# Samples multiplied in pairs in two column groups of TensorE's array, and a tenth table selected by matmul

## The diff under test

`product` no longer multiplies four samples in one matmul but makes two matmuls of two samples each, 52 columns against 52, from every second column. The first writes partitions 0 to 51 of the result, the second partitions 64 to 115, so they lie in two column groups of the array. A PSUM bank then holds eight quads in place of four, and a chunk has 8 banks in place of 16. `copy_z` moves 116 partitions, `rows_of` finds a sample's rows, and z takes half the space. The tenth smallest table (1250 rows, 10 blocks) moves from the gathered ones to the selected ones: 88 blocks in place of 78, 17 gathered tables in place of 18. The ring of one-hot sets has 5 places in place of 6, the ids of the selected tables are loaded in two pieces of five in place of three pieces of three, and in the first chunk the second piece is loaded after the last turn.

```diff
--- before.py
+++ after.py
@@ -28,7 +28,7 @@
 NF = 27
 ROWS = [125000, 12500, 1250, 1250, 12500, 12500, 12500, 1250, 1250, 12500, 1250, 1250, 1250, 12500,
         1000, 12500, 1250, 12500, 1000, 1250, 1000, 1250, 1000, 1000, 1250, 1250, 1000]
-N_SELECTED = 9
+N_SELECTED = 10
 SELECTED = sorted(range(NF), key=lambda f: ROWS[f])[:N_SELECTED]
 GATHERED = [f for f in range(NF) if f not in SELECTED]
 NG = len(GATHERED)
@@ -44,9 +44,9 @@
 SET = 5
 SETS = [(i, b, min(SET, n - b)) for i, n in enumerate(BLOCKS) for b in range(0, n, SET)]
 NS = len(SETS)
-SET_RING = 6
+SET_RING = 5
 AHEAD = SET_RING
-IDS_PIECE = 3
+IDS_PIECE = 5
 RAW_AHEAD = 4
 
 LO_BLOCKS = 4
@@ -57,12 +57,18 @@
 RP_PARTS = [(0, 112), (112, RP)]
 
 
+
 QUAD = 4
+GROUPS = 2
+WIDTH = QUAD // GROUPS
+GROUP_AT = [P // GROUPS * h for h in range(GROUPS)]
 NQ = CHUNK // QUAD
 NQ_TILE = TILE // QUAD
 NG1 = NF - 1
 MS = QUAD * NG1
-BANK_QUADS = 4
+MG = WIDTH * NG1
+Z_ROWS = GROUP_AT[-1] + MG
+BANK_QUADS = 8
 BANKS = NQ // BANK_QUADS
 BANKS_TILE = BANKS // TILES
 G_RING = 3
@@ -106,16 +112,17 @@
 
 STEPS_0 = [("select", 0), ("select", 1), ("turn0", 0), ("select", 2), ("turn0", 1), ("select", 3), ("turn0", 2),
            ("select", 4), ("turn0", 3), ("select", 5), ("turn0", 4), ("select", 6), ("turn1", 0), ("select", 7),
-           ("turn1", 1), ("select", 8), ("turn1", 2)] + PRODUCTS[0:4] + [("turn1", 3)] + PRODUCTS[4:8] + [
-           ("turn1", 4)] + PRODUCTS[8:]
+           ("turn1", 1), ("select", 8), ("turn1", 2), ("select", 9)] + PRODUCTS[0:2] + [("turn1", 3)] + PRODUCTS[2:4] + [
+           ("turn1", 4)] + PRODUCTS[4:]
 
 SELECTS = [("select", 0), ("select", 1), ("turn0", 0), ("select", 2), ("turn0", 1), ("select", 3), ("turn0", 2),
-           ("select", 4), ("turn0", 3), ("select", 5), ("turn0", 4), ("select", 6), ("select", 7), ("select", 8)]
-
-
-STEPS = SELECTS + [("turn1", 0), ("layer1", 0)] + PRODUCTS[0:4] + [("turn1", 1), ("layer1", 1)] + PRODUCTS[4:6] + [
-         ("turn1", 2), ("layer2", 0), ("turn1", 3), ("layer2", 1), ("turn1", 4)] + PRODUCTS[6:8] + [
-         ("layer3", 0)] + PRODUCTS[8:]
+           ("select", 4), ("turn0", 3), ("select", 5), ("turn0", 4), ("select", 6), ("select", 7), ("select", 8),
+           ("select", 9)]
+
+
+STEPS = SELECTS + [("turn1", 0), ("layer1", 0)] + PRODUCTS[0:2] + [("turn1", 1), ("layer1", 1)] + PRODUCTS[2:3] + [
+         ("turn1", 2), ("layer2", 0), ("turn1", 3), ("layer2", 1), ("turn1", 4)] + PRODUCTS[3:4] + [
+         ("layer3", 0)] + PRODUCTS[4:]
 
 STEPS_LAST = STEPS + [("last1", 0), ("last2", 0), ("last3", 0), ("last1", 1), ("last2", 1), ("last3", 1)]
 
@@ -136,7 +143,7 @@
 
 LAST_BY_POOL = [[0, 1, 2], [0, 0, 2]]
 
-ONE_HOT_AFTER = {0: [0, 1, 2], 3: [3, 4], 5: [5]}
+ONE_HOT_AFTER = {0: [0, 1, 2], 1: [3, 4]}
 assert sum(ONE_HOT_AFTER.values(), []) == list(range(AHEAD))
 
 
@@ -169,13 +176,14 @@
         feats = sb("feats", [P, NQ, NF, QUAD])
 
         z_at = nc.sbuf_base
-        z = sb("z", [P, QUAD * NG1 * NQ])
+        z_area = sb("z_area", [P, max(MG * NQ, 2304)])
+        z = nc.alloc_sbuf_tensor_at("z", [P, MG * NQ], F32, offset=z_at)
         pick = nc.alloc_sbuf_tensor_at("pick", [N_SELECTED, N_SELECTED, P], F32R, offset=z_at)
-        ids_first = nc.alloc_sbuf_tensor_at("ids_first", [N_SELECTED, CHUNK], I32, offset=z_at + 8192)
-        ids_first_r = nc.alloc_sbuf_tensor_at("ids_first_r", [N_SELECTED, CHUNK], F32R, offset=z_at + 12288)
-        ids_wide = nc.alloc_sbuf_tensor_at("ids_wide", [N_SELECTED * CHUNKS, CHUNK], I32, offset=z_at + 16384)
-        ids_narrow = nc.alloc_sbuf_tensor_at("ids_narrow", [N_SELECTED * CHUNKS, CHUNK], I16, offset=z_at + 20480)
-        assert 4 * QUAD * NG1 * NQ >= 24576 and 4 * N_SELECTED * P <= 8192
+        ids_first = nc.alloc_sbuf_tensor_at("ids_first", [N_SELECTED, CHUNK], I32, offset=z_at + 5120)
+        ids_first_r = nc.alloc_sbuf_tensor_at("ids_first_r", [N_SELECTED, CHUNK], F32R, offset=z_at + 6144)
+        ids_wide = nc.alloc_sbuf_tensor_at("ids_wide", [N_SELECTED * CHUNKS, CHUNK], I32, offset=z_at + 7168)
+        ids_narrow = nc.alloc_sbuf_tensor_at("ids_narrow", [N_SELECTED * CHUNKS, CHUNK], I16, offset=z_at + 8192)
+        assert 4 * N_SELECTED * P <= 5120 and N_SELECTED * CHUNKS <= P
         packed = sb("packed", [P, KC, CHUNK])
         packed_last = sb("packed_last", [P, KC, CHUNK])
         w1_sb = sb("w1_sb", [P, KC, H1])
@@ -200,9 +208,14 @@
         z_dram = nc.dram_tensor("z_dram", (QUAD, NG1 * NG1, NQ), F32, kind="Internal").ap()
         z_last = [nc.dram_tensor(f"z_last{j}", (NG1 * NG1, QUAD, NQ_TILE), F32, kind="Internal").ap()
                   for j in range(TILES)]
-        z_whole = z[:].rearrange("p (s g u) -> p s g u", s=QUAD, g=NG1)
-        z_half = [z[:, j * QUAD * NG1 * NQ_TILE:][:, 0:QUAD * NG1 * NQ_TILE].rearrange(
-            "p (s g u) -> p s g u", s=QUAD, g=NG1) for j in range(TILES)]
+        z_whole = z[:].rearrange("p (w g u) -> p w g u", w=WIDTH, g=NG1)
+        z_half = [z[:, j * MG * NQ_TILE:(j + 1) * MG * NQ_TILE].rearrange(
+            "p (w g u) -> p w g u", w=WIDTH, g=NG1) for j in range(TILES)]
+
+        def rows_of(of, s):
+
+            first = GROUP_AT[s % GROUPS] + s // GROUPS
+            return of[first:GROUP_AT[s % GROUPS] + MG:WIDTH, s // GROUPS]
 
 
         ps_ids = [ps_g[:, n, :] for n in range(G_RING)] + [ps_m[:].rearrange("p n s -> p (n s)"),
@@ -276,11 +289,11 @@
 
         def store_z(eng, to, of, s, done):
 
-            eng.dma_start(to[s].rearrange("(f g) u -> f g u", g=NG1), of[s:MS:QUAD, s]).then_inc(done, 16)
+            eng.dma_start(to[s].rearrange("(f g) u -> f g u", g=NG1), rows_of(of, s)).then_inc(done, 16)
 
         def store_last(eng, j, s, done):
 
-            eng.dma_start(z_last[j][:, s].rearrange("(f g) u -> f g u", g=NG1), z_half[j][s:MS:QUAD, s]
+            eng.dma_start(z_last[j][:, s].rearrange("(f g) u -> f g u", g=NG1), rows_of(z_half[j], s)
                           ).then_inc(done, 16)
 
 
@@ -470,8 +483,9 @@
                     at_least(pe, z_by_dve, BANKS // 2 * k)
                 for u in range(BANK_QUADS):
                     four = feats[:, n * BANK_QUADS + u, :, :].rearrange("p f s -> p (f s)")
-                    out = ps_g[0:MS, n % G_RING, u * QUAD * NG1:(u + 1) * QUAD * NG1]
-                    mm = pe.matmul(out, four[:, 0:MS], four[:, QUAD:QUAD + MS], start=True, stop=True)
+                    for h, at in enumerate(GROUP_AT):
+                        mm = pe.matmul(ps_g[at:at + MG, n % G_RING, u * MG:(u + 1) * MG], four[:, h:MS:GROUPS],
+                                       four[:, QUAD + h:QUAD + MS:GROUPS], start=True, stop=True)
                 mm.then_inc(products_made, 1)
 
             def layer1(m, half):
@@ -597,9 +611,9 @@
                 to, u0 = z_half[n // BANKS_TILE], n % BANKS_TILE * BANK_QUADS
             else:
                 to, u0 = z_whole, n * BANK_QUADS
-            src = ps_g[0:MS, n % G_RING, 0:BANK_QUADS * QUAD * NG1].rearrange(
-                "p (u g s) -> p s g u", u=BANK_QUADS, s=QUAD)
-            copy(to[0:MS, :, :, u0:u0 + BANK_QUADS], src).then_inc(done, 1)
+            src = ps_g[0:Z_ROWS, n % G_RING, 0:BANK_QUADS * MG].rearrange(
+                "p (u g w) -> p w g u", u=BANK_QUADS, w=WIDTH)
+            copy(to[0:Z_ROWS, :, :, u0:u0 + BANK_QUADS], src).then_inc(done, 1)
 
         @block.scalar
         def _(act):
@@ -687,7 +701,8 @@
                 for kind, i in steps(k):
                     if kind == "select":
                         copy_selected(k, i)
-                        if more and i % IDS_PIECE == IDS_PIECE - 1:
+
+                        if more and i % IDS_PIECE == IDS_PIECE - 1 and not (is_first(k) and i == N_SELECTED - 1):
                             load_ids_rep(k + 1, i // IDS_PIECE)
                         if is_first(k) and i + LO_AHEAD < N_SELECTED:
                             copy_hi(i + LO_AHEAD)
@@ -697,6 +712,8 @@
                         copy_turned(k, 0, i, more)
                     if kind == "turn1":
                         copy_turned(k, 1, i, more)
+                        if is_first(k) and i == NT - 1:
+                            load_ids_rep(k + 1, N_SELECTED // IDS_PIECE - 1)
                     if kind == "product":
                         if i % 2 == 0:
                             copy_z(act, copy, k, i, z_by_act)
```

## The program it belongs to

```python
e = jnp.stack([tbl_f[ids[:, f]] for f in range(27)], axis=1)      # (2048, 27, 128)
z = jnp.einsum('bfd,bgd->bfg', e, e)[:, TRIL_I, TRIL_J]           # 351 pairs, f > g
h = jnp.concatenate([z, dense_ctx], axis=1)                       # (2048, 367)
h = jnp.maximum(h @ W_top1 + b_top1, 0.0)                         # (367, 512)
h = jnp.maximum(h @ W_top2 + b_top2, 0.0)                         # (512, 256)
y = h @ W_top3                                                    # (256, 1)
```

## The kernel as it stood

| | |
|---|---|
| time, median of 3 | 395.48 us |
| the profiled execution: its time, its span | 395.5 us, 393.3 us |
| TensorE matmul busy | 363.4 us (92%) |
| GpSimd busy | 279.4 us (71%) |
| VectorE busy, ScalarE busy | 238.8 us (61%), 145.5 us (37%) |
| mean granted clock of TensorE | 0.983 |
| chain that ended last | GpSimd 47%, TensorE 28%, issue 17%, DMA 6% |

### Profiler output for the unedited kernel

One profiled execution on the slowest core, in us unless ns is written; L12 is line 12 of the kernel. 1 busy time (PEld: TensorE's weight loads), 2 busy tenths in 40 slices (PEclk: granted clock), 3 DMA queues, 4 the chain that ended last, 5 costly groups with the idle time before them and its releaser, 6 DMA issues.

```text
span 393.3 us, 8315 instructions
## 1 busy us (share of the span) xinstructions
PE 363.4 (92%) x2993; PEld 350.8 (89%) x2993; DVE 238.8 (61%) x266; ACT 145.5 (37%) x353; POOL 279.4 (71%) x311
## 2 busy tenths in 40 slices
PE   2959879999999999899998999899999999999966
PEld 2858769999999999899998999899998999999965
DVE  5998746954499337944499335954389345931312
ACT  6777323433332433333332333324332332424300
POOL 6777777777777777777777777777777777777130
PEclk9988989999999999999999999999999999999989
DMA  8997223432144323432144223432144323322230
GB/s 200 256 224 203 73 64 104 122 98 63 51 136 115 73 55 120 102 93 60 53 130 123 73 55 100 117 88 71 53 129 112 86 52 83 112 74 55 42 59 16
DMA packets 37378, 38.31 MB, mean 97 GB/s; under 512 B 21010, under 2 KB 30412, under 8 KB 37364
## 3 DMA queue, kind: packets, MB, share of 16 engines
q0 software_dynamic: 9568, 19.31, 18.6%
q1 hardware_dynamic: 18227, 14.28, 14.1%
q10 hardware_dynamic: 9569, 4.53, 5.4%
HBM read 32.51 MB, written 5.58 MB: 97 GB/s over the span
## 4 chain that ended last, share of the span: by engine, by line
POOL 47%; PE 28%; issue 17%; DMA 6%; POOLq 1%; DVE 1%; ACT 0%; ACTq 0%
POOL gathered L406 46%; PE ps_g L474 7%; PE ps_s L446 5%; PE ps_s L444 5%; PE ps_m L486 3%; DMA gathered<-tbl_dram,ids_now 2%; PE ps_t L456 2%; PE ps_m L494 2%; DMA gathered<-tbl_dram,ids_all 2%; PE ps_t L524 1%; PE ps_s L541 1%; DMA z_last<-z 1%; PE ps_g L524 1%; DMA packed_last<-z_last 1%; DMA ids_all<-ids_gathered_dram 0%
## 5 line engine op out<-in xcount | busy, mean ns | idle before, releaser
L406 POOL DMA_INDIRECT gathered<-tbl_dram,ids_now x252 | 238.3, 946 | 76.8 <-issue 75.6
L752 DVE TENSOR_TENSOR one_hot<-ids_rep,ps_r 125x1280 fp32r<-125x1280 int16 (+1 forms) x144 | 178.4, 1301 | 5.2 <-PE ps_s L446 5.1
L444 PE MATMUL ps_s<-one_hot,table_hi 125*128 125x256 f32 x624 | 156.2, 290 | 6.1 <-DVE table_lo L827 4.8
L446 PE MATMUL ps_s<-one_hot,table_lo 125*128 125x256 f32 x624 | 151.6, 283 | 0.0
L444 PEld LDWEIGHTS ps_s<-one_hot,table_hi 125*128 125x128 f32 x624 | 120.3, 193 | 7.0 <-issue 6.6
L446 PEld LDWEIGHTS ps_s<-one_hot,table_lo 125*128 125x128 f32 x624 | 120.4, 193 | 0.0
L474 PE MATMUL ps_g<-feats 128*104 128x104 f32 x1024 | 101.0, 258 | 0.6 <-ACT feats L607 0.5
L474 PEld LDWEIGHTS ps_g<-feats 128*104 128x104 f32 x1024 | 99.1, 174 | 2.1 <-ACT feats L607 0.7
L602 DVE COPY z<-ps_g 104x416 f32<-104x416 f32 x64 | 37.9, 592 | 103.8 <-PE ps_g L474 103.8
L607 ACT ACTIVATE feats<-ps_s 128x256 f32<-128x256 f32 x72 | 27.6, 383 | 102.4 <-PE ps_s L446 102.4
L607 ACT ACTIVATE feats<-ps_t 128x512 f32<-128x512 f32 (+1 forms) x80 | 44.3, 554 | 46.1 <-PE ps_t L456 39.6
(11 more groups left out here) (52 smaller groups left out, 97.9 us busy)
## 6 DMA issues: line engine op xcount, KB each, us to landing
z_dram<-z SPq DMA_DIRECT2D x28, 169.0 KB
ids_rep<-ids ACTq DMA_DIRECT2D x21, 192.0 KB, 4.9
gathered<-tbl_dram,ids_now POOLq DMA_INDIRECT x252, 2.5
table_raw<-tbl_dram SPq DMA_DIRECT2D x6, 448.0 KB
table_raw<-tbl_dram SPq DMA_DIRECT2D x3, 560.0 KB
packed<-z_dram SPq DMA_DIRECT2D x56, 29.2 KB
packed<-z_dram SPq DMA_DIRECT2D x28, 22.8 KB
gathered<-tbl_dram,ids_all POOLq DMA_INDIRECT x36, 7.1
```

The source lines that it names most:

```text
L406: pool.indirect_dma_start(gathered[:, j, s, :], None, tables[GATHERED[s]], bass.IndirectOffsetOnAxis(ids[:, s:s + 1], 0),).then_inc(rows_g ...
L444: pe.matmul(ps_s[:, i % 2, 0:CHUNK], table_hi[:, rows, :], picks, start=(first + b == 0), stop=False)
L446: mm = pe.matmul(ps_s[:, i % 2, 0:CHUNK], table_lo[:, rows, :], picks, start=False, stop=(first + b == BLOCKS[i] - 1))
L752: dve.tensor_tensor(one_hot[:, at % SET_RING, 0:n * CHUNK].rearrange("p (b s) -> p b s", b=n), ids_rep[0:RP, i, :].unsqueeze(1).broadcast_ ...
```

## Expected

The prediction took GpSimd's gathers and TensorE to share the loop's limit, with GpSimd alone setting the pace afterwards. Its terms summed as 395.5 - 20 - 2 + 4 = 377.5 us, range 370 to 405.

## Measured

Faster: a run takes 4.4% less time than it did.

The kernel took 378.0 us, the median of 4 runs (377.79 to 380.09), against 395.39 us before; the ratio is 0.956, interval 0.953 to 0.959.

The account below looks back on a forecast made before the run.

Parts of the forecast that it names:

- GpSimd loses 20 us in eight chunks: GpSimd's gathers: two fewer per chunk, 2.5 us each chunk, 20 us over eight chunks.
- GpSimd needs 0.6 us per chunk besides its gathers: GpSimd's loop: roughly 0.6 us per chunk on top of 34 x 1.25 = 42.5 us of gathers.
- The sum: Whole kernel's forecast time: 395.5 - 20 - 2 + 4 = 377.5 us.
- The two column groups work side by side: TensorE's product: 256 half-size instructions overlap in two column groups, about 5.9 us per chunk instead of 11.7.
- rival: TensorE's product: weight loads stay serial, 11.7 us or a little more per chunk, end near 409 us; chance of slower 0.33.
- Both engines share the limit before, so a change pays only if it relieves both: Loop before: GpSimd's gathers take 45.0 us of about 45.6, TensorE is busy 44.9 of 46.0; both must be relieved.
- TensorE then needs 41.2 us: TensorE per chunk after the change: about 44.9 - 5.9 + 2.2 = 41.2 us.
- GpSimd alone sets the pace: Loop after the change: TensorE's 41.2 us is less than GpSimd's 42.5 us plus roughly 0.6, so only GpSimd limits.
- The last chunk's products save 2 us: End of the kernel: the last chunk's final products shorten by about 2 us.
- 4 us come back through new waits and preparation: Whole kernel: new waits and the longer preparation of a tenth table may return 4 us.
- -2 and +4: Two terms of the forecast time: 2 us saved by shorter final products, 4 us returned by new waits and longer preparation.

## Afterwards

### Why the total was right, and which steps were not

The main cause is GpSimd's issue of gathers. It issues one every 1.25 us without a break, before and after, and the tenth table selected by matmul takes two of 36 out of every chunk: 45.0 us become 42.5 us. The last gather was issued at 362.8 us before and at 343.0 us after, 19.8 us earlier, which is 16 x 1.25 = 20 us. The product in two column groups brings no time of its own: with it and without the tenth table the kernel took 395.1 us against 394.9 before. What it does is keep TensorE below GpSimd: with the tenth table and the same small matmuls in an order that keeps them from running side by side, the kernel took 407.8 us in its one run.

Point by point:

- **GpSimd loses 20 us in eight chunks: right.** 19.8 us by the trace. Not all of it reaches the end of the kernel, as the last point says.
- **GpSimd needs 0.6 us per chunk besides its gathers: wrong.** It was the rest of a chunk of about 45.6 us, a figure that none of the prediction's rows shows. In the loop before, TensorE's waits for gathers lie 44.9 us apart ((297.57 - 162.87) / 3), which is 36 x 1.25, and after the change they lie 42.5 us apart, 34 x 1.25. The sum did not use the 0.6 us.
- **The two column groups work side by side: right, but the gain was put a little too large.** 256 instructions were put at 5.9 us per chunk and took 6.9; they follow at 25.8 ns where 5.9 / 256 = 23 ns were put. One group after the other they take 42.1 ns, 11.3 us, close to the 11.7 us that the prediction gave for its rival, in which the groups gain nothing from each other. The Trainium skill, page "TensorEngine Tiling (Array Packing)", Theoretical Speedup, gives up to 2x for a small dimension of at most 64; the trace agrees with the direction, 42.1 / 25.8 = 1.63x. The rival's total of 409 us lay outside the prediction's own range, which ended at 405; the run that keeps the groups from working side by side took 407.8 us.
- **Both engines share the limit before, so a change pays only if it relieves both: its reason was wrong.** The prediction took TensorE's busy 44.9 of 46.0 us as its need. In a chunk without waits TensorE took 43.6 us, 1.4 us less than GpSimd's 45.0, so GpSimd alone held the pace. Relief of TensorE is needed only because the tenth table adds to it.
- **TensorE then needs 41.2 us: too low.** With one gather fewer per tile in the loop, TensorE ran at its own pace, 41.9 us. Besides the product, the selecting stretch grew from 20.45 us (107.06 to 127.51 before) to 23.3 us (226.39 to 250.09 after, less 0.4 us of waiting), 2.85 us where 2.2 were put. The layers beside the pairs became slower too, which was put at nothing: from start to start eight instructions of the third layer took 0.84 us before and 0.98 after, twelve of the first layer 2.61 and 2.69. Why they did, no run shows. The 44.9 us that the prediction started from were 1.3 too high and hid part of all this. "GpSimd alone sets the pace" holds, as 30 selecting matmuls fewer per chunk left the time at 378.5 us against 378.0, but with 0.6 us to spare and not 1.3.
- **The last chunk's products save 2 us: wrong.** They did become shorter, 3.4 us in place of 6.1, but the end hangs on the way of the first tile's results through DRAM. TensorE's wait for that input rose from 2.4 to 5.1 us; from the last third layer to the end it is 393.3 - 367.1 = 26.2 us before and 376.2 - 349.8 = 26.4 us after.
- **4 us come back through new waits and preparation: wrong as put.** What came back is that TensorE reaches its last third layer 6.8 us after the last gather was issued (349.77 - 342.99), and before 4.4 us (367.11 - 362.76). That is 2.4 us, and with the 0.2 us above it gives the 17.1 us by which the span fell, within rounding: 19.8 - 2.4 - 0.2 = 17.2. The reason is where TensorE waits: at the fourth turn of a chunk's first tile, for the 16th gather of that tile. In the last chunk the two gathers saved come behind that one, so only 14 of the 16 count there. The last chunk's 16th gather was issued 17.3 us earlier than before (14 x 1.25 = 17.5), and the last third layer came 17.3 us earlier too.

That gather and TensorE's turn of its rows, first before, where the turn came without a wait, then after:

```profile
337.75 0.94 POOL L406 DMA_INDIRECT gathered<-tbl_dram,ids_now  x1 [0.30 <-issue]
341.26 0.60 PE L456 MATMUL ps_t<-ident,gathered 128*128 128x128 f32 x4
```

```profile
320.46 0.95 POOL L419 DMA_INDIRECT gathered<-tbl_dram,ids_now  x1 [0.30 <-issue]
323.06 0.66 PE L469 MATMUL ps_t<-ident,gathered 128*128 128x128 f32 x4 [0.42 <-DMA gathered<-tbl_dram,ids_now]
```

The turn itself came 18.2 us earlier, as it followed the issue by 3.5 us before and by 2.6 us after. From the turn to the third layer TensorE took 25.9 us before and 26.7 us after, which takes those 0.9 us back.

So two of the sum's terms, -2 and +4, were not what happened, and their total of +2 came near the measured +2.6 by chance.

### What to carry to other kernels

When two engines follow each other closely, take each one's pace from a stretch in which it waits for nothing, not from its busy share; here 98% busy hid 1.4 us of room per chunk. A faster stage off the limit gains nothing by itself, but it can pay for moving work from the limiting engine: look for such a pair of changes, and time each alone to see which one carries the gain. Matmuls that fill at most half of the array's columns are worth ordering so that neighbours fall into different column groups; here the order alone was worth about 30 us (378.0 against 407.8 us, the latter one run), since the slower order made TensorE the limit. And a saving on the limiting engine counts only up to the last piece of work that another engine waits for: here 14 of 16 gathers.

### What was not expected of the hardware

In the kernel with pairs and nine tables TensorE's clock fell at several of its waits. After a wait of 3.5 us the timeline shows transposes and selecting matmuls at half pace, and the stretches the granted clock (third column from the end) at 0.50, the lower level of 1.2 GHz, and back at 1.00 some microseconds later:

```profile
247.55 1.11 PE L468 MATMUL ps_t<-ident,gathered 128*128 128x128 f32 x4 [3.50 <-DMA gathered<-tbl_dram,ids_now]
248.31 0.56 PE L456 MATMUL ps_s<-one_hot,table_hi 125*128 125x256 f32 x1
248.67 0.41 PE L458 MATMUL ps_s<-one_hot,table_lo 125*128 125x256 f32 x1
248.89 0.41 PE L456 MATMUL ps_s<-one_hot,table_hi 125*128 125x256 f32 x1
```

```profile
247.30:250.00 2.70, 2.45 (x12) 2.46 (x13) 0.00 (x0) 0.69 (x2) 2.09 (x3) 0.50 0.36 89
250.00:253.00 3.00, 3.00 (x25) 3.00 (x25) 2.17 (x2) 1.07 (x3) 2.39 (x3) 0.89 0.36 97
253.00:257.00 4.00, 4.00 (x38) 4.00 (x37) 4.00 (x4) 1.24 (x4) 2.93 (x4) 1.00 0.36 78
```

Matmuls that came every 0.12 us came every 0.21 us. Not every such wait did this: after one of 3.3 us, at 112.5 us, the granted clock stayed at 1.00. It cost no time here, since GpSimd set the pace, but part of the room won on TensorE was lost again after its waits.

Weight loads seem to run side by side as well. In the kernel before, a one-column matmul behind a load of 128 columns took 105 ns (0.84 us for eight in the third layer); an estimate by columns from that is 43 ns for 52, and one column group after the other the pairs do take 42.1 ns. The 25.8 ns in turn are less than such a load, so by that estimate loads of different column groups overlap too; no run tried the loads alone.

The selecting matmuls slowed a little, at a granted clock of 1.00. From start to start they came every 116.8 ns in the mean before and every 116.7 ns with pairs and nine tables, and every 119.6 to 119.8 ns in the four kernels with ten tables (from 100 to 330 us, without those beside a transpose or at the lower clock). So the slowing comes with the tenth table, or with what moved along with it, as the smaller ring of one-hot sets, and not with the pairs. It makes about 0.5 us per chunk (176 x 3 ns); what does it stays open.
